# Layer 1 feed-forward: inverse lengths and deviations by Ln and Exp on ScalarE, with activation tables loaded by hand

## The edit

Table loads are written by hand for the whole program: `table` keeps track of the loaded set and loads another where the function needs it, at the place of the call. The dummy activations go. In layer 1's feed-forward the inverse lengths are Exp(-0.5 * Ln(.)) on ScalarE after a floor on VectorE; the variance is a full-width product with the matrix of means, so that every partition has it, and its inverse root is Ln and Exp on ScalarE, placed between the copies of the heads and the second squares.

```diff
+SERVED = {"exp_and_others": (ACT.Exp, ACT.Tanh), "sigmoid_and_others": (ACT.Sigmoid, ACT.Tanh), "sqrt_and_others": (ACT.Sqrt,),
+          "natural_log_exp_and_others": (ACT.Ln, ACT.Exp), "gelu_and_others": (ACT.Gelu, ACT.Tanh), "silu_and_others": (ACT.Silu, ACT.Tanh)}
+SET_OF = {ACT.Exp: "exp_and_others", ACT.Tanh: "sigmoid_and_others", ACT.Sigmoid: "sigmoid_and_others", ACT.Sqrt: "sqrt_and_others",
+          ACT.Ln: "natural_log_exp_and_others", ACT.Gelu: "gelu_and_others", ACT.Silu: "silu_and_others"}
...
-    def bring_table(self, func):
-
-        self.tables += 1
-        self.nc.scalar.activation(self.spare[:, self.tables - 1:self.tables], self.const["cols"][:, 0:1], func)
+    def table(self, func):
+
+        if func in SET_OF and func not in SERVED.get(self.loaded, ()):
+            self.loaded = SET_OF[func]
+            self.nc.scalar.preload_act_table_set(self.loaded)
...
                 act.wait_ge(decay_ready, 1)
+                core.table(ACT.Exp)
                 nc.scalar.activation(undecay[:], cum[:], ACT.Exp, scale=-1.0).then_inc(act_step, 1)
...
-                nc.tensor.matmul(small(2)[:, 0:1], csquare, core.const["mean"][:, 0:1], start=True, stop=True).then_inc(var_done, 1)
-
-            def spread_std(u):
-                pe.wait_ge(std_inverted, u + 1)
-                nc.tensor.matmul(small(3), std.broadcast_to([P, P]), core.const["ident"], start=True, stop=True).then_inc(spread, 1)
+                nc.tensor.matmul(small(2), core.const["mean"], csquare, start=True, stop=True).then_inc(var_done, 1)
...
-            def root_lengths(u):
-                act.wait_ge(summed, 2 * u + 2)
-                nc.scalar.activation(lengths[:, u % 2], lengths[:, u % 2], ACT.Sqrt).then_inc(rooted, 1)
+            def invert_lengths(u):
+                act.wait_ge(floored, u + 1)
+                core.table(ACT.Ln)
+                nc.scalar.activation(lengths[:, u % 2], lengths[:, u % 2], ACT.Ln).then_inc(length_logs, 1)
+                act.wait_ge(length_logs, u + 1)
+                core.table(ACT.Exp)
+                nc.scalar.activation(lengths[:, u % 2], lengths[:, u % 2], ACT.Exp, scale=-0.5).then_inc(inverted, 1)
+
+            def invert_std(u):
+                act.wait_ge(var_done, u + 1)
+                if u:
+                    act.wait_ge(gained, u)
+                core.table(ACT.Ln)
+                nc.scalar.activation(std, small(2), ACT.Ln, bias=eps).then_inc(std_logs, 1)
+                act.wait_ge(std_logs, u + 1)
+                core.table(ACT.Exp)
+                nc.scalar.activation(std, std, ACT.Exp, scale=-0.5).then_inc(std_inverted, 1)
...
                 if live(b):
                     for i in range(4):
                         copy_heads(b, i)
+                if live(e):
+                    invert_std(e)
                 if live(a):
                     make_square(a, 1)
...
-                    core.bring_table(ACT.Gelu)
+                    core.table(ACT.Gelu)
                     take_gelu(e)
                 if live(c):
                     copy_y(c)
                 if live(a):
-                    core.bring_table(ACT.Sqrt)
-                    root_lengths(a)
+                    core.table(ACT.Ln)
+                    invert_lengths(a)
                     copy_values(a)
                 if live(b):
-                    core.bring_table(ACT.Exp)
                     take_exp(b)
...
-            def invert_lengths(u):
-                dve.wait_ge(rooted, u + 1)
-                one = lengths[:, u % 2]
-                nc.vector.tensor_scalar(one, one, 1e-12, None, ALU.max).then_inc(floored, 1)
-                dve.wait_ge(floored, u + 1)
-                nc.vector.reciprocal(one, one).then_inc(inverted, 1)
+            def floor_lengths(u):
+                dve.wait_ge(summed, 2 * u + 2)
+                nc.vector.tensor_scalar(lengths[:, u % 2], lengths[:, u % 2], 1e-24, None, ALU.max).then_inc(floored, 1)
...
-            def keep_variance(u):
-                dve.wait_ge(var_done, u + 1)
-                if u:
-                    dve.wait_ge(spread, u)
-                nc.vector.tensor_scalar(std, small(2)[:, 0:1], eps, None, ALU.add).then_inc(var_kept, 1)
-
             def gain_norm(u):
-                dve.wait_ge(spread, u + 1)
-                nc.vector.tensor_tensor(hold, small(3), hold, ALU.mult).then_inc(gained, 1)
+                dve.wait_ge(std_inverted, u + 1)
+                dve.wait_ge(held, u + 1)
+                nc.vector.tensor_tensor(hold, hold, std, ALU.mult).then_inc(gained, 1)
...
-            def power(u):
-                pool.wait_ge(var_kept, u + 1)
-                nc.gpsimd.tensor_tensor(std, std, minus_half, ALU.pow).then_inc(std_inverted, 1)
```

More of the change, by code:

```diff
@@ L125, in __init__ @@
         self.later = []
-        self.tables = 0
+        self.loaded = None
         self.due = ()
@@ L323, in _ @@
                     for dst, src in halves(j):
+                        core.table(func)
                         ins = nc.scalar.activation(dst, src, func or ACT.Identity, scale=scale, bias=0.0 if bias is None else bias)
@@ L441, in _ @@
         def _(act):
-            core.bring_table(ACT.Sqrt)
+            core.table(ACT.Sqrt)
             for k in range(len(blocks)):
@@ L452, in _ @@
                 act.wait_ge(var_done, k + 1)
+                core.table(ACT.Sqrt)
                 nc.scalar.activation(by_tile(std[:, k], k), by_tile(bank(k, 1), k), ACT.Sqrt, bias=eps[0:step]).then_inc(rooted, 1)
             if then:
-                core.bring_table(then)
+                core.table(then)
             if gain is not None:
@@ L1133, in head_norms @@
         block, squared, summed, rooted, floored, inverted, spread, normed = mem.enter_context(core.stage(
-            "squared", "summed", "rooted", "floored", "inverted", "spread", "normed"))
+            "squared", "summed", "floored", "length_logs", "inverted", "spread", "normed"))
         @block.tensor
@@ L1396, in _ @@
                         act.wait_ge(hidden_ready, i - 1)
+                    core.table(ACT.Silu)
                     nc.scalar.activation(gated[:, i % 2, :], core.bank(i % 2), ACT.Silu).then_inc(silu_done, 1)
@@ L1923, in l1_ffn @@
         top, sums = sb([P, H16], "top"), sb([P, H16], "sums")
-        csquare, hold, std, xn = sb([P, P], "csquare"), sb([P, P], "hold"), sb([P, 1], "std"), sb([P, P], "xn")
+        csquare, hold, std, xn = sb([P, P], "csquare"), sb([P, P], "hold"), sb([P, P], "std"), sb([P, P], "xn")
         gelu, prod = sb([P, 3, P], "gelu"), sb([P, 3, P], "prod")
-        minus_half, eps = sb([P, 1], "minus_half"), core.const["cols"][:, 0:1]
+        eps = core.const["cols"][:, 0:1]
         with core.stage("cleared", "narrowed", "shifted") as (block, cleared, narrowed, shifted):
@@ L1932, in _ @@
                     nc.gpsimd.memset(a, 0.0).then_inc(cleared, 1)
-                nc.gpsimd.memset(minus_half, -0.5).then_inc(cleared, 1)
-                pool.wait_ge(cleared, 4)
+                pool.wait_ge(cleared, 3)
             @block.vector
@@ L1950, in l1_ffn @@
         stream = ExitStack()
-        block, tokens_loaded, ffn_loaded, edge_stored, values_stored, windows_loaded, values_made, values_copied, table_made, made, squared, rotated, summed, rooted, floored, inverted, added, scaled, \
+        block, tokens_loaded, ffn_loaded, edge_stored, values_stored, windows_loaded, values_made, values_copied, table_made, made, squared, rotated, summed, floored, length_logs, inverted, added, scaled, \
             heads_turned, heads_copied, scores_ready, max_found, \
             max_taken, probs_ready, probs_summed, sums_inverted, probs_scaled, probs_turned, probs_copied, y_done, y_copied, projected, \
-            middle_ready, middle_added, centred, centre_squared, held, var_done, var_kept, std_inverted, spread, gained, normed, gate_done, up_done, \
+            middle_ready, middle_added, centred, centre_squared, held, var_done, std_logs, std_inverted, gained, normed, gate_done, up_done, \
             gelu_done, gated, ffn_done, x_added, x_shifted = stream.enter_context(core.stage(
-                "tokens_loaded", "ffn_loaded", "edge_stored", "values_stored", "windows_loaded", "values_made", "values_copied", "table_made", "made", "squared", "rotated", "summed", "rooted", "floored", "inverted",
+                "tokens_loaded", "ffn_loaded", "edge_stored", "values_stored", "windows_loaded", "values_made", "values_copied", "table_made", "made", "squared", "rotated", "summed", "floored", "length_logs", "inverted",
                 "added", "scaled", "heads_turned", "heads_copied", "scores_ready", "max_found", "max_taken", "probs_ready", "probs_summed", "sums_inverted", "probs_scaled",
                 "probs_turned", "probs_copied", "y_done", "y_copied", "projected", "middle_ready", "middle_added", "centred",
```

(13 more changed lines are left out.)

## The computation

```python
def l2norm(t):
    return t / jnp.maximum(jnp.linalg.norm(t, axis=-1, keepdims=True), 1e-12)

def attn_layer(x, Wqkv, qs, ksc, Wo):
    q, k, v = ...                        # x @ Wqkv, by heads
    q = l2norm(q) * qs
    k = l2norm(k) * ksc
    q = q * cos * scale + rotate_half(q) * sin * scale
    k = k * cos * inv + rotate_half(k) * sin * inv
    out = local_attention(q, k, v)       # softmax over a window and the one before it
    return out @ Wo

def ffn_layer(x, g, bln, W1, b1, W2, b2):
    mu = x.mean(-1, keepdims=True)
    var = ((x - mu) ** 2).mean(-1, keepdims=True)
    xn = (x - mu) / jnp.sqrt(var + 1e-05) * g + bln
    hg = xn @ W1 + b1
    a, gate = jnp.split(hg, 2, -1)
    return a * jax.nn.gelu(gate, approximate=False) @ W2 + b2
```

## Baseline

| what | before |
|---|---|
| time, median of 3 runs | 1313.17 us |
| the profiled execution's own time | 1310.48 us |
| its span, slowest core | 1308.7 us |
| mean granted TensorE clock of the cores | 0.943 to 0.953 of full speed |
| busy TensorE matmuls, VectorE, ScalarE, GpSimd | 88%, 61%, 56%, 24% of the span |
| table loads on line L224 (`bring_table`), each 1283 ns | x81, 103.9 us |
| dummy activations on line L224 | x91, 187 to 207 ns each |

### One profiled run, no edit

One profiled execution on the slowest core, in us unless ns is written; L12 is line 12 of the kernel. 1 busy time (PEld: TensorE's weight loads), 2 busy tenths in 40 slices (PEclk: granted clock), 3 DMA queues, 4 the chain that ended last, 5 costly groups with the idle time before them and its releaser, 6 DMA issues. The chain is left out here.

```text
span 1308.7 us, 31556 instructions; the slowest of 8 cores (1298.6 to 1308.7 us)
## 1 busy us (share of the span) xinstructions
PE 1150.5 (88%) x12092; PEld 777.2 (59%) x12092; DVE 797.0 (61%) x2062; ACT 736.2 (56%) x1462; POOL 313.3 (24%) x269
## 2 busy tenths in 40 slices
PE   6998989987989779999999999997868889889787
PEld 2795646654546446666666766676644456448473
DVE  3652436656955478778778877885269944345332
ACT  3323332226858557777777777775348867236242
POOL 1230000000000164455545545552043100020000
PEclk9898889988999999999999999999869999879987
DMA  3000057003000146345343534331078105000000
GB/s 65 13 1 1 1 165 199 1 1 97 1 1 1 27 128 155 96 115 150 99 152 83 154 99 128 83 99 50 10 213 205 26 13 188 1 0 1 1 1 3
DMA packets 52417, 92.50 MB, mean 71 GB/s; under 512 B 9891, under 2 KB 27933, under 8 KB 50957
## 3 DMA queue, kind: packets, MB, share of 16 engines
q1 hardware_dynamic: 50893, 89.69, 25.2%
q10 hardware_dynamic: 1376, 0.80, 0.3%
HBM read 69.83 MB, written 20.64 MB: 69 GB/s over the span
## 5 line engine op out<-in xcount | busy, mean ns | idle before, releaser
L1643 PE MATMUL ps<-work,prob 128*128 128x128 f32 (+1 forms) x768 | 120.9, 283 | 16.8 <-ACT prob L1683 8.2
L1643 PEld LDWEIGHTS ps<-work,prob 128*128 128x128 f32 (+1 forms) x768 | 95.0, 148 | 57.2 <-ACT prob L1683 36.5
L224 ACT ACT_TABLE_LOAD x81 | 103.9, 1283 | 30.4 <-PEq L146 29.1
L2401 POOL TENSOR_TENSOR rows<-rows,sined 128x1024 f32<-128x1024 f32 x48 | 113.3, 2361 | 31.7 <-DVE sined L2299 31.7
L2020 PE MATMUL ps<-Wqkv,shifted 128*128 128x512 f32 x192 | 101.1, 630 | 15.7 <-POOL shifted L2411 4.1
L2396 POOL TENSOR_TENSOR rows<-rows,lengths 128x1024 f32<-128x1024 f32 x48 | 91.1, 1901 | 88.7 <-DVE lengths L2271 87.1
L212 PE MATMUL ps<-idle 128*128 128x512 bf16 x352 | 102.2, 423 | 7.9 <-PEq L146 7.9
L1707 DVE TENSOR_REDUCE top<-ps 128x1 f32<-128x512 f32 (+1 forms) x128 | 72.5, 581 | 50.1 <-PE ps L1634 49.9
L1683 ACT ACTIVATE prob<-ps,top 128x154 f32<-128x154 f32 (+1 forms) x192 | 83.3, 498 | 5.4 <-DVE top L1707 4.6
L2191 ACT ACTIVATE square<-ps 128x512 f32<-128x512 f32 x96 | 57.2, 598 | 28.2 <-PE ps L2020 26.4
L1610 ACT COPY turned<-ps 128x512 f32<-128x512 f32 (+1 forms) x104 | 60.2, 581 | 19.7 <-PE ps L1643 19.4
(11 more groups left out here) (558 smaller groups left out, 2558.8 us busy)
## 6 DMA issues: line engine op xcount, KB each, us to landing
by_window<-values_of_tokens SPq DMA_DIRECT2D x48, 512.0 KB, 6.5
values_of_tokens<-values SPq DMA_DIRECT2D x24, 512.0 KB, 3.0
Wqkv<-in_L_ffn_Wqkv SPq DMA_DIRECT2D x6, 1536.0 KB, 11.2
relative<-shared SPq DMA_DIRECT2D x8, 768.0 KB, 8.4
window<-relative SPq DMA_DIRECT2D x32, 160.0 KB, 5.2
Wo<-in_L_ffn_Wo SPq DMA_DIRECT2D x6, 512.0 KB, 9.0
gate<-in_L_ffn_gate SPq DMA_DIRECT2D x9, 256.0 KB, 7.9
up<-in_L_ffn_up SPq DMA_DIRECT2D x9, 256.0 KB, 8.2
```

The costliest lines, as they stand in the source:

```text
L224: self.nc.scalar.activation(self.spare[:, self.tables - 1:self.tables], self.const["cols"][:, 0:1], func)
L1643: mm = nc.tensor.transpose(turned_at(i)[:, g, k, :], prob[:, i % PR, g, a:a + m], core.const["ident"])
L2401: nc.gpsimd.tensor_tensor(a, a, sined[:, kind, :], ALU.add).then_inc(added, 1)
```

## Expected

It took the loop through TensorE, VectorE and ScalarE in layer 1's feed-forward pipeline, 18.61 us a step, as the bound; 1313.2 - 2.9 + 1 + 5 = about 1316 us, range 1307 to 1324 us.

## Timing with the edit

Run time went up by 2.2%.

| what | before | after |
|---|---|---|
| time, median | 1311.93 us (6 runs) | 1340.85 us (6 runs) |
| ratio, 95% interval | 1 | 1.0216 [1.0159, 1.0273] |
| span of the profiled execution, slowest core | 1308.7 us | 1331.8 us |
| spans of its cores | 1298.6 to 1308.7 us | 1321.0 to 1331.8 us |
| mean granted TensorE clock of the cores | 0.943 to 0.953 | 0.942 to 0.953 |

The kernel is 2.2% slower by the ratio. One run of each kernel lies far off (1387.67 us before, 1391.46 us after) and the ratio leaves both out, and of the five runs after that it keeps, two (1347.25 and 1349.07 us) have two cores at a granted clock of 0.923 to 0.928, without which the mean lies 22 us over that of before instead of 28. The profiled executions differ by 23 us. The work that was to go is gone: ScalarE is busy 25 us less.

What follows compares the result with a forecast made beforehand.

Steps and rivals of the forecast that it cites:

- the loop that sets the step: Layer 1's feed-forward pipeline, period 18.61 us: scores on TensorE, VectorE's maximum, ScalarE's exponential, VectorE's sum to scaling, back to TensorE.
- VectorE's variance add: In layer 1's feed-forward loop: it holds the reciprocal back from 614.56 to 614.68; removing it gains 0.12 us a step.
- behind the scaling TensorE works back to back: In layer 1's feed-forward: TensorE waits 0.20 us for prob at 616.24, then has work without gaps until the next scores.
- Ln and Exp fit in ahead of the second squares: On ScalarE in each step: at 128x128 they should take 0.3 to 0.4 us each and fit there.
- the third table load: On ScalarE in each step: 1.28 us plus a 0.20 us dummy; removing it buys nothing, since ScalarE idled 1.43 us.
- 24 x 0.12 = 2.9 us: Layer 1's feed-forward pipeline: total gain over its 24 steps from dropping the variance add, 2.9 us.
- 5 us for the other layers: Outside this layer: some ten loads become exposed, up to 1.28 us each, partly absorbed by pipeline starts; 5 us lost.
- 1 us for the drain: Last two steps: reloading the Ln set costs 2 x 1.28 us, against about 1 us saved per step; about 1 us lost.
- The first load of the program: At the program's start: this table load falls away, counted within the 5 us lost outside this layer.

## Looking back

### Why the prediction was wrong

The forecast was 1316 us, 0.2% over the 1313.17 us known then, in a range of 1307 to 1324 us. Measured were 1330.0 us and more in every run, a ratio of 1.0216 [1.0159, 1.0273]: about 28 us by the ratio and 23 us between the profiled executions.

**The main cause was missing from it.** The forecast said that of the loop that sets the step only VectorE's variance add changes, and that behind the scaling TensorE works back to back. It doesn't name VectorE's product of the norm, which so stands in the sum with a change of nothing, and without a reason. But the full-width variance puts the deviation into SBUF, so the product reads two SBUF operands, and it is issued while GpSimd adds the sine part into `rows`. In one step of the changed kernel GpSimd's addition runs from 601.98 to 604.34 us and the product from 603.24 to 604.49, 1.25 us instead of 0.28 us. The activation behind it and TensorE's widening (the MLP's first product) wait for it: the widening had 0.34 us of slack before and now waits 0.51 us, and the period of a step goes from 18.62 to 19.27 us, 13.7 us over 21 full steps. With the operand put into PSUM alone the product took 0.28 us, the period was 18.49 us and the ratio fell from 1.0216 to 1.0107, though GpSimd's addition still ran beside it. With GpSimd's addition cut to 8 columns, and the operands left in SBUF, the product also took 0.28 us and the period was 18.49 us. So it takes both, the second SBUF operand and GpSimd at work. The Trainium skill states this in "SBUF — State Buffer", section "Who interferes with whom": a VectorE instruction with two SBUF inputs contends with a GpSimd instruction that reads SBUF, and the one that issues first fully blocks the other. By that rule the product that starts at 603.24 waits until 604.34; the trace agrees, with its end at 604.49 and GpSimd's own 2.36 us unchanged.

**What the forecast had going out of the loop was right in size.** It said that VectorE's variance add goes, worth 0.12 us a step, and that Ln and Exp fit in ahead of the second squares at 0.3 to 0.4 us each. They took 0.43 and 0.31 us, the Ln a little over that, and with the collision out of the way the period was 18.49 us, 0.13 under the 18.62 of before. It said too that the third table load buys nothing, and ScalarE did wait longer for VectorE instead: 2.85 us ahead of one exponential where it had been 1.43 us. What failed was the claim that nothing else on the loop changes: the product put 0.78 us on it (19.27 against 18.49 us). Nor did the 24 x 0.12 = 2.9 us of the forecast's sum arrive as time, as told below.

**The price of the table loads was right in kind and too small.** The forecast saw that loads written by hand behind a wait are exposed, where the loads that were placed automatically ran ahead of it, and took 5 us for the other layers and 1 us for the drain. Moving all of them ahead of their waits gave back 9.0 us by the traces (medians over the cores), 5.1 us ahead of the first scaling of the probabilities in the pipeline and 3.9 us behind the last, and the ratio to the kernel before was 1.0097 [1.0064, 1.013]. In layer 0's attention the load of Exp now starts after 2.07 us of waiting for VectorE instead of before it. The drain has three loads of 1.28 us behind waits, the one for the last exponentials among them, which the forecast hadn't counted. The first load of the program didn't fall away either: there is still one ahead of the first copy.

**The two causes together explain the outcome.** 13.7 and 9.0 us make 22.7 of the 23 us between the profiled executions. With both taken away the kernel took 1315.48 us, 1.0016 [0.9997, 1.0034] of the one before. The gain of 0.13 us a step doesn't show in that time: some steps are longer than the median, by 11.5 us in sum against 5.3 us before. Pauses of TensorE inside its runs of like matmuls are about half of that increase (7.7 us against 4.4 us, the longest 2.84 us). Behind one of 1.66 us TensorE's granted clock was 0.66 in mean over the next 5 us, part of them at the lower of its two levels (1.2 of 2.4 GHz), and the step was 3.3 us longer. Why the pauses are longer there is open.

### What to carry to other kernels

When an operand of a VectorE instruction moves from PSUM to SBUF, look for what GpSimd does at that moment: here the shape said 0.28 us, and the instruction lasted until GpSimd was done. Keep one operand in PSUM where ScalarE can as well write there. When table loads are written by hand, call each ahead of the waits of its activation, or what was hidden can become 1.28 us on the path, as here. And an engine's freed time is worth nothing until its wait in the loop is read: here 25 us less of ScalarE went with a slower kernel.

### What the hardware showed that wasn't expected

- A VectorE product with two SBUF operands, held up by GpSimd, ends 0.15 us after GpSimd's instruction. The profile counts the wait as busy time of VectorE (1252 ns against 280), not as idle time, so no chain of waits names GpSimd.
- GpSimd isn't slowed by the collision: its addition into `rows` takes 2.36 us with it and 2.37 us without.
- A pause of TensorE went with more loss than its own length: with both causes away, behind one of 1.66 us TensorE's granted clock fell from 1.00 to a mean of 0.66 over 5 us, part of them at the lower of its two levels, six matmuls took 1.65 us instead of 0.94, and the step was 3.3 us longer.
- A switch of the table costs little beyond the load itself in these traces. At 32.61 the load takes 1.28 us and the activation starts at 33.90, 0.01 us behind it. The Trainium skill, in "ScalarE: Activation LUTs", section "What ACT_TABLE_LOAD costs", gives 1283 ns for the load, as measured here, and about 1380 ns of drain on top. Here the measurement differs: in the drain of the pipeline the load at 934.07 starts 0.02 us after the copy before it has ended (933.46 + 0.59), and the activation behind it starts at 935.36.
